# A gated recurrent layer between attention and a mixture of experts: one batch at a time in a written-out order

### What is the reference?

```python
def rmsnorm(x, w, eps=1e-6):
    return x * rsqrt(mean(x * x, -1) + eps) * w
def bitlinear(x, w, eps=1e-6):
    xn = x * rsqrt(mean(x * x, -1) + eps)
    s = 127.0 / clip(max(abs(xn), -1), 1e-5)
    xq = clip(round(xn * s), -128, 127) / s
    ws = 1.0 / clip(mean(abs(w)), 1e-5)
    return xq @ (clip(round(w * ws), -1, 1) / ws).T

x = x + xattn(layernorm(x), ctx, bias, Wq, Wk, Wv, Wo)
h = layernorm(x)                                   # the recurrent layer
residual = h
a = rmsnorm(h, attn_norm_w)
i = bitlinear(a, w_i)
f = lower + (1 - lower) * sigmoid(bitlinear(a, w_f))
i = swish(i) * (1 - f)
o = scan(h_t = f_t * h_{t-1} + i_t)
g = bitlinear(a, w_g)
residual = bitlinear(rmsnorm(o, g_norm_w) * swish(g), w_o) + residual
gate, y = split(bitlinear(rmsnorm(residual, mlp_norm_w), w_gate))
x = x + residual + bitlinear(swish(gate) * y, w_down)
logits = layernorm(x) @ Wr + br                    # the router; then top 2 of 8 experts
```

### What was edited?

The recurrence is written per batch, and each engine's program is a hand-written list of calls that interleaves the four batches. Two norms in a row become one root: the square is taken of the row times its gain, and the inner eps is carried over by `least_centred` and `least`. The rounded rows stay f32 (with the rounding constant added), are transposed as f32, and ScalarE takes the constant off as it copies them out of PSUM to bf16. The residual's norm, its gain, the gate's gain and the joining of the residual to `x1` go from VectorE to GpSimd. The projections `f` and `i` are 16 matmuls of 128 columns per batch (before: 4 matmuls of 512 columns per tile of rows). The router's norm, transpose and logits are done per batch inside the recurrence, its constants and small loads earlier, and the tables of Sigmoid and Exp are loaded ahead of their use. The diff, cut to its core:

```diff
@@ vector_attention
-            for b in range(B - 1):
-                add_attention(b)
-            finish(QUADS - 1)
-            add_attention(B - 1)
+            return add_attention, finish
@@ vector_recurrence: one example of each kind
-            def gain_rows(key, gain, src):
-                for b in tokens:
-                    ...
-                    dve.wait_ge(*rooted.at(key, b))
-                    dve.scalar_tensor_tensor(rows_f[:, b, :], src(b), scalars(key)[:, b:b + 1], gains[:, gain, :],
-                                             ALU.mult, ALU.mult).then_inc(*gained.made(key, b))
+            def centre(b):
+                dve.wait_ge(*x1_added.at(b))
+                dve.bn_stats(stats[:, b, :], x1[:, b, :]).then_inc(*own.made())
+                dve.wait_ge(*own.last())
+                dve.bn_aggr(meanvar[:, b, :], stats[:, b, :]).then_inc(*row_measured.made(1, b))
+                dve.wait_ge(*row_measured.at(1, b))
+                dve.scalar_tensor_tensor(rows_f[:, b, :], x1[:, b, :], meanvar[:, b, 0:1], gains[:, 0, :],
+                                         ALU.subtract, ALU.mult).then_inc(*centred.made(b))
-                for b in tokens:
-                    dve.wait_ge(*rounded.at(key, b))
-                    dve.tensor_scalar(integers(key, b), quantised(key, b), ROUND_MAGIC, 127.0, ALU.subtract,
-                                      ALU.min).then_inc(*whole.made(key, b))
+            def quantise(key, b):
+                ...
+                dve.tensor_scalar(quantum, top_of, root, 1e-5, ALU.mult, ALU.max).then_inc(*own.made())
+                dve.wait_ge(*own.last())
+                dve.reciprocal(factor, quantum).then_inc(*own.made())
+                dve.tensor_scalar(tok[:, i, one], quantum, wmean[:, 0, mat:mat + 1], None, ALU.mult)
+                dve.wait_ge(*own.last())
+                dve.tensor_scalar(factor, factor, root, 127.0, ALU.mult, ALU.mult).then_inc(*factored.made(key, b))
-                dve.tensor_tensor(x1[:, b, :], x1[:, b, :], resid[:, b, :], ALU.add).then_inc(*x2_added.made(b))
+            def add_down(b):
+                dve.wait_ge(*x1_joined.at(b))
+                dve.wait_ge(*down_done.at(b))
+                dve.scalar_tensor_tensor(x1[:, b, :], psum[:, eight.of["down", b], :], tok[:, 3, b:b + 1],
+                                         x1[:, b, :], ALU.mult, ALU.add).then_inc(*x2_added.made(b))
+            prepare()
+            add_attention(0)
+            centre(0)
+            add_attention(1)
+            centre(1)
+            add_attention(2)
+            finish(QUADS - 1)
+            peak("a", 0, centred.at(0))
+            ...
+            quantise("m", 0)
+            add_output(1)
+            gate_state(2)
+            peak("o", 2, gated_rows.at(2))
+            recur(3)
+            quantise("o", 2)
+            swish_up(0, 0)
+            ...
+            normalise_x2(3)
+            best_of(0)
+            ...
@@ scalar_recurrence
+            def copy_whole(key, b):
+                act.wait_ge(*whole_turned.at(key, b))
+                act.activation(q_intT[:, :, tokens_of(b)],
+                               psum[:, eight.of[key, b], :].rearrange("p (k t) -> p k t", t=P), ACT.Identity,
+                               bias=magic[:, 1:2], scale=1.0).then_inc(*whole_copied.made(key, b))
@@ tensor_recurrence
+            def turn_whole(key, b):
+                pe.wait_ge(*rounded.at(key, b))
+                w = take((key, b), whole_copied.at(key, b))
+                for k in range(DT):
+                    mm = pe.transpose(psum[:, w, k * P:(k + 1) * P], rows_f[:, b, k * P:(k + 1) * P], ident[:, :])
+                mm.then_inc(*whole_turned.made(key, b))
+            def route(b):
+                ...
+                for k in range(DT):
+                    mm = pe.matmul(psum[:, w, 0:EXPERTS], xmT[:, k, tokens_of(b)], wr[:, k, :], start=(k == 0),
+                                   stop=(k == DT - 1))
+                mm.then_inc(*logits_done.made(b))
@@ gpsimd_recurrence
-            root("rr", "rr", D)
-            root("a", "a_rn", D)
-            ...
+            def keep_residual(b):
+                pool.wait_ge(*row_rooted.at(1, b))
+                pool.tensor_scalar(resid[:, b, :], x1[:, b, :], meanvar[:, b, 0:1], scalars("rstd1")[:, b:b + 1],
+                                   ALU.subtract, ALU.mult).then_inc(*residual.made(b))
+            def gain_gate(b):
+                pool.wait_ge(*g_swished.at(b))
+                pool.tensor_tensor(gate_rows[:, b, :], gate_rows[:, b, :], gains[:, 1, :],
+                                   ALU.mult).then_inc(*g_gained.made(b))
+            def gain_residual(b):
+                pool.wait_ge(*o_added.at(b))
+                pool.tensor_tensor(rows_f[:, b, :], resid[:, b, :], gains[:, 2, :],
+                                   ALU.mult).then_inc(*mlp_gained.made(b))
+            def join_residual(b):
+                pool.wait_ge(*o_added.at(b))
+                pool.tensor_tensor(x1[:, b, :], x1[:, b, :], resid[:, b, :], ALU.add).then_inc(*x1_joined.made(b))
@@ tensor_experts, vector_experts, scalar_experts, gpsimd_experts: the router's start goes out
-            for b in range(B + 1):
-                ...
-                    for k in range(DT):
-                        mm = pe.transpose(psum[:, w, k * P:(k + 1) * P], xm[:, b, k * P:(k + 1) * P], ident[:, :])
-                ...
-            mm.then_inc(*routed_t.made("logits"))
```

More of the change, by code:

```diff
@@ L1058, in perceiver_block @@
[L1058 to L1063, removed]
@@ L1077, in perceiver_block @@
[L1077 to L1082, removed]
+        up_gated_v = events("up_gated_v", [(b, i) for b, i in up_order if i != SHARED])
+        down_done, x2_added = events("down_done", tokens), events("x2_added", tokens)
+        rows_out = events("rows_out", [*tokens, "meta"], 16)
@@ new lines, in tokens_of, with take, turn_quantum, project @@
+        def tokens_of(b):
+            return slice(b * P, (b + 1) * P)
+        def tensor_recurrence(pe):
+            for w in range(8):
+                ring = scores if w in scores.banks else work
+                eight.freed[w] = (ring.freed[w] if w in ring.banks else weighted.at(QUADS - 1),)
+            def take(use, *freed):
+                w, free = eight.take(use, freed)
+                for one in free:
+                    pe.wait_ge(*one)
+                return w
+            def turn_whole(key, b):
[4 more added lines that the diff above has]
+                mm.then_inc(*whole_turned.made(key, b))
+            def turn_quantum(b):
+                pe.wait_ge(*spread_ready.at(b))
+                w = take(("row", b), row_copied.at(b))
+                pe.transpose(psum[:, w, 0:P], spread[:, b, :], ident[:, :]).then_inc(*row_turned.made(b))
+            def project(mat, b):
+                if (mat, b) == ("f", 0):
+                    pe.wait_ge(*ternary_in.at("all"))
+                pe.wait_ge(*whole_copied.at("a", b))
+                w = take((mat, b), fi_scaled.at(mat, b))
+                for c in range(DT):
+                    for k in range(DT):
+                        mm = pe.matmul(psum[:, w, c * P:(c + 1) * P], tern[mat][:, k, c * P:(c + 1) * P],
+                                       q_intT[:, k, tokens_of(b)], start=(k == 0), stop=(k == DT - 1))
+                mm.then_inc(*fi_done.made(mat, b))
+            def project_gate(b):
+                w = take(("g", b), g_swished.at(b))
@@ new lines, in turn_state, with multiply_output @@
+            def turn_state(b):
+                pe.wait_ge(*scanned.at(b))
+                w = take(("state", b), gated_rows.at(b))
+                for c in range(DT):
+                    mm = pe.transpose(psum[:, w, c * P:(c + 1) * P], scan[:, 2, b, c * P:(c + 1) * P], ident[:, :])
+                mm.then_inc(*state_turned.made(b))
+            def multiply_output(b):
+                pe.wait_ge(*whole_copied.at("o", b))
+                w = take(("o_product", b), o_added.at(b))
+                for k in range(DT):
+                    mm = pe.matmul(psum[:, w, :], q_intT[:, k, tokens_of(b)], tern["o"][:, k, :], start=(k == 0),
+                                   stop=(k == DT - 1))
+                mm.then_inc(*o_done.made(b))
@@ new lines, in multiply_up @@
+            def multiply_up(b, i):
+                lo, count = GROUPS[i]
+                if i == 0:
+                    pe.wait_ge(*whole_copied.at("m", b))
+                w_gate = take(("gate", b, i), up_swished.at(b, i))
+                w_up = take(("up", b, i), up_copied.at(b) if i == SHARED else up_gated_v.at(b, i))
+                for w, base in ((w_gate, 0), (w_up, INNER)):
+                    for k in range(DT):
+                        mm = pe.matmul(psum[:, w, 0:count], q_intT[:, k, tokens_of(b)],
+                                       tern["gate"][:, k, base + lo:base + lo + count], start=(k == 0),
+                                       stop=(k == DT - 1))
```

(315 more changed lines are left out.)

857 lines of the change are left out of this document (395 added, 462 removed).

### Where does the old version spend its time?

One profiled execution on the slowest core, in us unless ns is written; L12 is line 12 of the kernel. 1 busy time (PEld: TensorE's weight loads), 2 busy tenths in 40 slices (PEclk: granted clock), 3 DMA queues, 4 the chain that ended last, 5 costly groups with the idle time before them and its releaser, 6 DMA issues.

```text
span 1111.9 us, 17471 instructions
## 1 busy us (share of the span) xinstructions
PE 1004.4 (90%) x7041; PEld 785.1 (71%) x7046; DVE 569.1 (51%) x1184; ACT 433.9 (39%) x560; POOL 237.1 (21%) x201
## 2 busy tenths in 40 slices
PE   7899999999999998999999995537569999999997
PEld 6587777887777886777887772224259999977774
DVE  4326984547873747863539844887642111111110
ACT  2111884163873273872416862366311011111110
POOL 0302810004800004800007503442210011100000
PEclk9999999999999999999999998768758999999999
DMA  7193844236826127815118627000039998699800
GB/s 265 38 186 77 192 121 143 99 115 131 178 68 260 67 94 163 179 56 185 53 47 185 150 89 289 1 0 1 2 94 379 387 331 294 209 369 310 283 10 13
DMA packets 77897, 169.85 MB, mean 153 GB/s; under 512 B 7560, under 2 KB 17800, under 8 KB 72944
## 3 DMA queue, kind: packets, MB, share of 16 engines
q1 hardware_dynamic: 75696, 163.84, 48.1%
q0 software_dynamic: 2112, 4.80, 1.9%
HBM read 118.97 MB, written 16.10 MB: 121 GB/s over the span
## 4 chain that ended last, share of the span: by engine, by line
PE 79%; DVE 9%; issue 3%; ACT 3%; DMA 3%; POOL 2%; SPq 0%; DVEq 0%; POOLq 0%; ACTq 0%
PE psum L1628 10%; PE psum L457 9%; PE psum L437 6%; PE psum L1658 6%; PE psum L472 6%; PE psum L1643 5%; PE psum L376 5%; PE psum L393 5%; PE psum L394 5%; PE psum L395 5%; PE psum L377 5%; PE psum L378 5%; DMA ctx_raw<-in_ctx_t 2%; PE psum L498 1%; PE psum L425 1%
## 5 line engine op out<-in xcount | busy, mean ns | idle before, releaser
L625 DVE CUSTOM_DVE_ANT_0 prob<-psum,biasmap,top 128x512 f32<-128x512 f32 x192 | 144.2, 751 | 22.2 <-PE psum L437 13.1
L882 POOL CAST stack<-kT 128x2048 fp32r<-128x2048 f32 x32 | 63.1, 1979 | 407.8 <-ACT kT L758 394.7
L796 ACT ACTIVATE prob<-prob,top 128x2048 f32<-128x2048 f32 x64 | 128.5, 2008 | 34.2 <-DVE top L625 34.0
L457 PE MATMUL psum<-ident,prob 128*128 128x128 f32 x1024 | 134.8, 274 | 7.1 <-ACT probT L804 4.3
L457 PEld LDWEIGHTS psum<-ident,prob 128*128 128x128 f32 x1024 | 116.2, 141 | 28.0 <-issue 12.4
L1628 PE MATMUL psum<-xT,wring 128*128 128x128 f32 (+3 forms) x1024 | 134.1, 292 | 0.6 <-ACT xT L1916 0.6
L1628 PEld LDWEIGHTS psum<-xT,wring 128*128 128x128 f32 x1024 | 132.0, 193 | 2.8 <-issue 1.9
L804 ACT COPY probT<-psum 128x1024 f32<-128x1024 f32 x96 | 96.6, 1011 | 51.7 <-PE psum L472 50.3
L758 ACT COPY kT<-psum 128x512 f32<-128x512 f32 x64 | 37.6, 587 | 198.6 <-PE psum L378 191.9
L1839 DVE TENSOR_SCALAR hidden<-psum,b 128x128 f32<-128x128 f32 (+3 forms) x64 | 23.7, 370 | 162.5 <-PE psum L1628 162.4
L393 PE MATMUL psum<-wv_hi,ctx_part 128*128 128x512 f32 x256 | 100.3, 392 | 0.0
(11 more groups left out here) (240 smaller groups left out, 1532.6 us busy)
## 6 DMA issues: line engine op xcount, KB each, us to landing
wring<-in_w SPq DMA_DIRECT2D x64, 1024.0 KB, 9.5
ctx_raw<-in_ctx_t SPq DMA_DIRECT2D x15, 1024.0 KB, 6.1
stack<-stack SPq DMA_DIRECT2D x32, 256.0 KB, 4.8
early_stack<-early_stack SPq DMA_DIRECT2D x28, 256.0 KB, 5.0
ternary<-ternary_weights SPq DMA_DIRECT2D x1, 6272.0 KB, 24.4
prob<-in_w_gate_t SPq DMA_DIRECT2D x1, 5632.0 KB, 17.6
stack<-key_stack SPq DMA_DIRECT2D x20, 256.0 KB, 4.0
query_stacks<-prob SPq DMA_DIRECT2D x16, 256.0 KB, 5.4
```

The costliest lines, as they stand in the source:

```text
L457: mm = pe.transpose(psum[:, w + i, j * P:(j + 1) * P], prob[:, prob_slot(n, j), kt * P:(kt + 1) * P], ident[:, :])
L625: dve.tensor_tensor_reduce(prob[:, slot, keys], psum[:, scores.of[n, j, c], :], biasmap[:, keys], 1.0, top[:, h, (c + 1) % 2:(c + 1) % 2 + ...
L796: act.activation(prob[:, slot, :], prob[:, slot, :], ACT.Exp, bias=top[:, h, 1:2], scale=-1.0, accum_out=top[:, h, 2:3]).then_inc(*raised. ...
```

### How long did it take before?

| | before |
|---|---|
| median of 3 runs | 1119.21 us (1118.59 to 1120.12) |
| the profiled execution | 1113.68 us, span 1111.9 us |
| TensorE matmul busy | 1004.4 us (90%) |
| VectorE busy | 569.1 us (51%) |
| ScalarE busy | 433.9 us (39%) |
| GpSimd busy | 237.1 us (21%) |
| mean granted TensorE clock | 0.952 |

### Did it help?

The edit saved 3.3% of the run time.

| | before | after |
|---|---|---|
| median | 1118.90 us (1117.91 to 1120.12, 4 runs) | 1081.84 us (1077.97 to 1084.19, 4 runs) |
| ratio, 95% interval | | 0.9665 (0.9633 to 0.9697) |
| the profiled execution | 1113.68 us, span 1111.9 us | 1084.19 us, span 1082.5 us |
| VectorE busy | 569.1 us | 551.8 us |
| ScalarE busy | 433.9 us | 434.6 us |

The account below looks back on a forecast made before the run. VectorE and four-batch hand-overs were taken to bound the kernel; about 80 us left, less 4 to 6, plus 15 to 20 and 5 to 10, made some 100 instead of 134.9 us: 1119 - 34 = 1085 us, between 1069 and 1101.

Parts of the forecast that it names:

- VectorE and the hand-overs of four-batch steps bound the kernel there: From 683.4 to 807.9 us VectorE is busy 97.73 of 124.50 us; the other 27 us are turns between engines.
- Some 18 us leave VectorE: In that stretch 13 us of conversions, gains and last adds go, plus an estimated 5 of norm, copies and small operations.
- That work counts in full toward the time: The work taken off VectorE was to shorten the stretch by its whole length, leaving about 80 us.
- GpSimd ends with 65 us, below VectorE, and so does not bind: GpSimd loses 12 of 28 roots (7 us), gains twelve 512-wide operations of 1.34 us and four norms: some 65 us.
- 4 to 6 us of the first batches' work run while TensorE still multiplies the attention: Work of batches 0 to 2 starts during the attention's multiplications, taking 4 to 6 us out of the stretch.
- A tail of 15 to 20 us with nothing beside it, and 5 to 10 us of waits from the fixed order: The last batch's peak through logits runs alone, 15 to 20 us; waits in fixed order add 5 to 10.
- All behind the logits only moves forward: Everything after the logits, experts included, keeps its length and comes earlier by the same 34 us.
- The way to the other side: Stalling fixed queues, GpSimd's 1.34 us operations and f32 transposes prevent overlap: stretch 140 us, time 1124 us; slower: chance 0.04.

### Why was the prediction right, and which of its steps were not?

The forecast was 1085 us, 34 us less, from a stretch that was to shrink from 134.9 to some 100 us between the last addition of the attention's output and the last logits. The median is 1081.84 us, 37.1 us less than 1118.90, and that stretch is 98.4 us in the trace after (689.32 to 787.69).

The main cause of the outcome is the order. With the same work on the same engines (gains, norm and joining on VectorE), the program that does each step for all four batches took 1103.49 us and the one that interleaves the batches 1080.51 us: 23.0 us. From the first `x1` to the last logits VectorE was idle 40.1 us in the first and 16.2 us in the second, for 91.4 and 92.6 us of work. TensorE's granted clock rose with it, from 0.76 to 0.88 over that stretch, and its share in the 23 us isn't separated. The other part, 14.8 us, is what the step-by-step program with the new arithmetic gained over the kernel before (1118.33 to 1103.49 us).

Point by point:

- *VectorE and the hand-overs of four-batch steps bound the kernel there.* Right, by the pair above: a change of the order alone, which gives the waiting engines another batch's work, is worth 23.0 us.
- *Some 18 us leave VectorE.* Right in size: its work in the stretch fell from 102.35 to 85.13 us, 17.2 us.
- *That work counts in full toward the time.* This step failed. The residual's norm, the gate's and the residual's gain and the joining of the residual, 7.5 to 8.7 us of the 17 by the runs with and without them, went to GpSimd, and they bought nothing: with all four back on VectorE the interleaved kernel took 1080.51 us and with them on GpSimd 1081.84 us, inside one another's spread. In the step-by-step order the move even cost 4.9 us (medians 1103.49 and 1108.34 us; the single runs, 1100.99 to 1106.56 and 1105.21 to 1114.28, just overlap), and one wait of VectorE of 7.0 us for a row of four residual norms stands in the slower one. GpSimd took 2.16 us for a residual norm and 1.27 to 1.38 us for the others, against 0.57 and 0.69 to 1.01 us on VectorE in the interleaved kernel. The two gains stand in each batch's chain, and the norms and joins in GpSimd's queue ahead of roots that the chains need. For the 9.7 us of work that left VectorE without going to GpSimd (conversions to integers, norms made one) no run tells what they count by themselves.
- *GpSimd ends with 65 us, below VectorE, and so does not bind.* The size was right, 68.5 us, the conclusion only in part: an average over the stretch hid that in its first part GpSimd is the fullest engine, 14.52 of 15 us from 700 to 715 us, and VectorE waits 7.5 us in all for its roots. But taking the four operations off it again (46.2 us instead of 68.5) and giving them to VectorE left the time where it was, so GpSimd alone doesn't set it either.
- *4 to 6 us of the first batches' work run while TensorE still multiplies the attention.* Right in size: up to the end of the last addition to `x1` VectorE did 8.74 us of work, where it did 3.06, so 5.7 us ran early. The first quantising factor started 3.8 us behind that end, where the step-by-step programs have 8.8 us. What this alone is worth in time no run shows. A still earlier start brought nothing: with the roots of three batches ahead of GpSimd's residual norms the first factor came 3.3 us earlier, the last batch's 2.9 us later, and the time was 1081.16 us. With VectorE's wait for the small loads, and with it the first two centrings, behind three additions the time was 1081.44 us, but the first factor then came 3.0 us later, measured from the attention's last copy of `inverse`, so what that wait costs stays open.
- *A tail of 15 to 20 us with nothing beside it, and 5 to 10 us of waits from the fixed order.* The sum was near, 20 to 30 us, where VectorE is idle 22.0 of the 98.4 us (76.4 us of work), but the division was wrong. From the last batch's peak to its logits it is 16.5 us (771.20 to 787.69), yet the other batches' down products and router norms lie beside it, so that VectorE is busy 13.0 of the 16.5 us and only 3.5 us of the idle time are there; 18.5 us lie ahead of it, not 5 to 10. The router per batch is a part of that filled tail: with its norms and products behind the last down product the kernel took 1087.44 us, 5.6 us more. TensorE then needed 11.2 us for the router's transposes and products instead of 6.7, at a granted clock of 0.57 and not 0.90, so a part of that price comes with the lower clock.
- *All behind the logits only moves forward.* Right: 18.5 and 267.7 us, where it was 19.0 and 268.3.

The way to the other side, batches that hardly overlap behind GpSimd's operations, did not come about, but it pointed at the engine that the start of the interleaved batches waits for.

Not tried: the single root and the f32 transposes each by itself, so how the 14.8 us divide among them stays open. Nor were the small loads tried earlier: VectorE's first addition waited for them until 679.0 us and came 10.0 us behind the attention's last copy of `inverse`, where it was 7.5 us in the kernel before.

### What carries over to other kernels?

Where a stage goes step by step over a few independent batches and the busiest engine is idle a third of the time, try first to write the engines' lists so that the batches interleave: here it gave 23 us, and handing some 8 us of VectorE's work to GpSimd gave nothing. Before moving work to an idler engine, look at its busy time in parts of the stage, at the ratio of the two engines' times for the same row, and at whether the operation stands in a chain; GpSimd was busy 63% of this stage on average and 97% of 15 us near its start. Look too at what the moved work does to the operations that stay: VectorE was rid of 12.2 us of operations, and its busy time fell by 7.5. If a reordering only moves a wait from the first batch to the last, as it did here with GpSimd's roots, another order of the same queue is not the next thing to try.

### What did the runs show of the hardware?

Operations of VectorE got slower while GpSimd ran beside them. The `scalar_tensor_tensor` of `scan` with two SBUF inputs took 0.68 us in the kernel before and 0.86 to 1.67 us after (1.33 in the mean), and 0.73 in the mean with the residual's norm and joining and the two gains back on VectorE. The conversion of `z` took 0.88 us alone and 1.95 us when it began behind an operation of GpSimd. From the timeline of the kernel after, VectorE's rows and GpSimd's beside them:

```profile
767.59 1.28 POOL L1820 TENSOR_TENSOR z<-z,up 128x512 f32<-128x512 f32 x1 [1.37 <-ACT up L1618]
767.67 1.95 DVE L1406 TENSOR_SCALAR z_int<-z 128x1408 bf16<-128x1408 f32 x1
769.54 0.60 DVE L1397 SCALAR_TENSOR_TENSOR z<-psum,tok,z 128x384 f32<-128x384 f32 x1
770.07 0.88 DVE L1406 TENSOR_SCALAR z_int<-z 128x1408 bf16<-128x1408 f32 x1
```

The excess, 1.07 us, is close to what was left of GpSimd's 1.28 us. The Trainium skill, in "SBUF — State Buffer", section "Who interferes with whom", says that a port pair shared by VectorE and GpSimd is an exclusive lock: VectorE contends for it in a two-port mode, or with two SBUF inputs against a GpSimd instruction that reads SBUF, and in the two-port mode the one that comes second is blocked for the other's whole instruction. The rows agree; that the conversion ran in a two-port mode no run shows.

A row costs GpSimd more than VectorE, and by how much depends on the operation: 1.27 us and 0.68 us for a product of two SBUF tiles of 512, but 2.08 to 2.40 us and 0.54 us for (x - mean) * rstd, while GpSimd did 512 columns of a multiply and add by two columns of scalars in 1.09 us in the kernel before. The Trainium skill, in "GPSIMD Engine Reference", section "4.1 Engine selection", puts operations with two tensor inputs at about twice VectorE's time and those with one input at about line rate; the first agrees with the rows, the second doesn't hold for the subtract and multiply, and the measurement decides.

TensorE's work follows its granted clock: the router's 16 transposes and 32 products took 429 and 352 ns each where they stood together behind TensorE's wait, and 280 and 267 ns between the batches' other work, at a granted clock of 0.57 and 0.90.

And the attention part, instruction for instruction the same, reached its last copy of `inverse` between 662.9 and 669.3 us in eight profiled executions. A difference of 5 us between two single traces at one absolute time is no sign of a change; compare the length of a stretch between two named instructions.
